# Graph attention with a feed-forward block: the neighbour maximum of layer two's softmax from broadcast logits instead of transposed ones

**Profiler page.** How to read it: one execution, slowest core, us unless ns; L and a number is a source line. 1 busy time by engine, 2 the same in 40 slices (tenths; PEclk the granted TensorE clock), 3 DMA queues, 4 the chain that set the end, 5 groups by cost and what they waited for, 6 DMA issues and landing times.

```text
span 2955.8 us, 50045 instructions
## 1 busy us (share of the span) xinstructions
PE 2834.1 (96%) x17738; PEld 2648.7 (90%) x17739; DVE 2185.1 (74%) x5871; ACT 1254.3 (42%) x2721; POOL 855.7 (29%) x1298
## 2 busy tenths in 40 slices
PE   8999999799999999999999789999999999999997
PEld 8999999699999999999999678888888888888886
DVE  5876754577776776767767488888888888888885
ACT  2332222333333333333333256565565565655652
POOL 1570075111101101011010143443444434434441
PEclk9999999799999999999999799999999999999999
DMA  5643344333323333233332444554554645545541
GB/s 184 199 145 132 130 131 155 138 107 121 118 100 116 114 116 117 99 124 110 113 118 73 136 129 124 134 151 122 141 141 124 158 121 137 150 117 151 135 106 41
DMA packets 150452, 375.10 MB, mean 127 GB/s; under 512 B 34870, under 2 KB 34886, under 8 KB 150191
## 3 DMA queue, kind: packets, MB, share of 16 engines
q1 hardware_dynamic: 87822, 246.67, 24.4%
q0 software_dynamic: 62368, 125.09, 17.8%
HBM read 268.79 MB, written 104.45 MB: 126 GB/s over the span
## 4 chain that ended last, share of the span: by engine, by line
PE 76%; DVE 11%; POOL 5%; issue 5%; ACT 3%; DMA 1%; POOLq 0%; ACTq 0%; DVEq 0%
PE banks L681 38%; PE bank L681 23%; PE banks L831 4%; PE banks L799 2%; PE banks L840 2%; DVE mixed L1582 2%; POOL stat_c L606 2%; DVE mixed L1560 2%; POOL stat_c L608 2%; ACT ffn_v L2054 1%; PE banks L693 1%; PE banks L989 1%; DVE ffn_v L1745 1%; ACT xn L2039 1%; PE bank L814 1%
## 5 line engine op out<-in xcount | busy, mean ns | idle before, releaser
L1947 ACT ACTIVATE hT_hi<-banks 128x512 fp32r<-128x512 f32 x316 | 171.3, 593 | 530.4 <-PE banks L840 530.2
L681 PE MATMUL banks<-w_hi,hT_lo 128*128 128x344 f32 x1264 | 328.5, 321 | 0.0
L681 PE MATMUL banks<-w_lo,hT_hi 128*128 128x344 f32 x1264 | 327.9, 320 | 0.0
L681 PE MATMUL banks<-w_hi,hT_hi 128*128 128x344 f32 x1264 | 327.5, 320 | 0.0
L1582 DVE SCALAR_TENSOR_TENSOR mixed<-banks,small_f,mixed 128x256 f32<-128x256 f32 x632 | 261.9, 477 | 82.4 <-PE banks L831 81.8
L1931 ACT ACTIVATE T<-HG,small_f 128x256 f32<-128x256 f32 x632 | 265.2, 497 | 119.1 <-DVE small_f L1548 119.1
L578 POOL DMA_INDIRECT HG<-table,slot_meta x158 | 158.0, 1000 | 508.3 <-DVE mixed L1574 461.9
L681 PE MATMUL bank<-wfc_hi,hT_hi 128*128 128x512 f32 x632 | 262.7, 416 | 7.5 <-DVE x L1721 5.6
L572 POOL DMA_INDIRECT G<-table,slot_meta x80 | 85.5, 1068 | 611.3 <-DVE GS_lo L1532 492.2
L1590 DVE SCALAR_TENSOR_TENSOR hT_lo<-banks,hT_hi 128x512 fp32r<-128x512 f32 x316 | 202.2, 681 | 71.1 <-ACT hT_hi L1947 71.0
L681 PE MATMUL bank<-wfc_hi,hT_lo 128*128 128x512 f32 x632 | 250.0, 396 | 0.0
(11 more groups left out here) (270 smaller groups left out, 7451.2 us busy)
## 6 DMA issues: line engine op xcount, KB each, us to landing
HG<-table SPq DMA_DIRECT2D x78, 1032.0 KB, 6.8
table<-rowa SPq DMA_DIRECT2D x79, 516.0 KB
table<-rowb SPq DMA_DIRECT2D x79, 516.0 KB, 2.7
xin<-bfc_bc POOLq DMA_DIRECT2D x79, 256.0 KB, 4.1
x<-fb_twice POOLq DMA_DIRECT2D x79, 256.0 KB, 11.2
xa<-in_x SPq DMA_DIRECT2D x39, 512.0 KB, 5.0
xin<-in_x SPq DMA_DIRECT2D x78, 256.0 KB, 3.0
out<-x SPq DMA_DIRECT2D x78, 256.0 KB, 2.6
```

Of the source, the lines that this page charges most:

```text
L681: ins = pe.matmul(o, l[:, k, :], r[:, k, a:z], start=(k == 0 and i == 0), stop=(k == last and i == 2), skip_group_check=True)
L1947: act.activation(hT[u][0][:, 4 * half:4 * half + 4, :].rearrange("p k n -> p (k n)"), bank[3 + half], ACT.Relu).then_inc(relu_hi, 1)
```

**Starting point.**

- median of 3 runs: 2951.76 us
- the profiled execution: 2957.47 us
- its span: 2955.8 us
- stage one, first products of stage two: 0 to 517 us, from 546 us
- stage two until stage three's first gather: 546 to 1664 us
- stage three: 1669 us to the end

**Reference program.**

```
def gat_conv(x, src, dst, W, a_src, a_dst, bias):
    h = (x @ W).reshape(n, H, C)                      # H = 4, C = 256
    al_s = jnp.einsum('nhc,hc->nh', h, a_src)
    al_d = jnp.einsum('nhc,hc->nh', h, a_dst)
    e = leaky_relu(al_s[src] + al_d[dst], 0.2)
    emax = segment_max(e, dst)
    w = exp(e - emax[dst])
    alpha = w / segment_sum(w, dst)[dst]
    return segment_sum(h[src] * alpha[:, :, None], dst) + bias
...
h = relu(gat_conv(x, src, dst, W1, a_src1, a_dst1, b1))
h = relu(gat_conv(h, src, dst, W2, a_src2, a_dst2, b2))
x = x + (h @ Wfc + bfc)
x = x + ffn(layernorm(x))
```

**Patch.** In stage two, for all pairs but the first, the maximum is made another way. ScalarE writes the slots' four logits from `G1` to a DRAM tensor of 128x4 numbers (`post`) and reads them back broadcast to all partitions into `slot_rows` (`fetch`): each partition, a node, then has all 128 slots' logits. VectorE makes `NM` from the transposed one-hot (`strangers`, nodes by slots), adds it to `slot_rows`, read with heads outside and slots inside, into `AM` (1024 numbers a partition), and takes the maximum of that (`maximum_of_rows`). The eight transposes of `AM` are gone from the iterations, and the four additions on ScalarE. The two transposes of `OH` move to after `turn_mixed(n, 0)` and are made for pair m; `target_values(n)` stands right behind `turn_mixed(s, 1)`. On VectorE `scale_low` moves ahead of `evict(s, 0)`. `slot_rows` takes the place of `fb2_sb` and so `fb2_twice` is made before stage two. The first pair and stage three keep the old way; `mask` there also waits for `edge_max`.

```diff
+        fb2_end = base.end
         fb2_sb = base.take("fb2_sb", [EX, D])
+        slot_rows = Space(nc, fb2_end).take("slot_rows", [P, P, HEADS])
...
+        AM_nodes = AM[:, :, :].rearrange("p h e -> p (h e)").rearrange("p (u h e) -> p u h e", u=2, h=HEADS)
...
+                def turn_onehot_alone(s):
+
+                    wait(pe, norm, 4 * s.Q)
+                    pe.wait_ge(onehot, s.Q + 1)
+                    for u, turned in ((0, maskedT), (1, onehotT)):
+                        pe.transpose(ohT_ps[:, u, :], OH[s.b][:, u * P:(u + 1) * P].bitcast(F32), ident[:, :]).then_inc(turned, 1)
...
+                pe.wait_ge(bias_in, 16 * 5)
+                pe.matmul(bank[7], ones_ex[:, :], fb2_sb[:, :], start=True, stop=True).then_inc(fb2_sum, 1)
                 total = overflow_total(pe)
+                pe.wait_ge(c_const, 1)
...
                 def fast_b():
                     prepare(pair_of(0, 0))
+                    turn_onehot_alone(pair_of(1, 0))
                     for q in range(PAIRS):
-                        s, n = pair_of(q, 0), pair_of(q + 1, 0)
+                        s, n, m = (pair_of(q + i, 0) for i in (0, 1, 2))
                         dense(s, 0, (0, 1))
                         if 1 in s.us:
                             aggregate(s, 1)
-                        dense(s, 0, (2,))
-                        if n:
-                            turn_masked(n)
-                        dense(s, 0, (3,))
+                        dense(s, 0, (2, 3))
                         if 1 in s.us:
                             turn_mixed(s, 1)
                         if n:
-                            turn_onehot(n)
-                        dense(s, 0, (4, 5))
-                        if n:
                             target_values(n)
-                        dense(s, 0, (6, 7))
+                        dense(s, 0, (4, 5, 6, 7))
                         if n:
                             sum_weights(n)
...
                         if n:
                             turn_mixed(n, 0)
+                        if m:
+                            turn_onehot_alone(m)
...
+                def strangers(s):
+
+                    v.wait_ge(onehotT_copied, s.Q + 1)
+                    v.wait_ge(masked, s.Q)
+                    v.tensor_scalar(NM[:, :], ohT[:, :, :].rearrange("p u e -> p (u e)"), -1.0, BIG, ALU.add, ALU.mult).then_inc(nomatch, 1)
+
+                def maximum_of_rows(s):
+
+                    v.wait_ge(rows_in, 16 * s.Q)
+                    v.wait_ge(nomatch, s.Q + 1)
+                    v.wait_ge(maskedT, s.Q)
+                    v.wait_ge(edge_max, s.Q)
+                    v.tensor_tensor(AM_nodes, slot_rows.rearrange("p e h -> p h e").unsqueeze(1).to_broadcast([P, 2, HEADS, P]),
+                                    NM[:, :].rearrange("p (u e) -> p u e", u=2).unsqueeze(2).to_broadcast([P, 2, HEADS, P]),
+                                    ALU.add).then_inc(masked, 1)
+                    v.wait_ge(masked, s.Q + 1)
+                    v.tensor_reduce(small[s.b].amax, AM_nodes, AX.X, ALU.max).then_inc(edge_max, 1)
...
                     for q in range(PAIRS):
                         s, n, m = (pair_of(q + i, 0) for i in (0, 1, 2))
+                        if n:
+                            maximum_of_rows(n)
                         if 1 in s.us:
                             mix(s, 1)
                         if n:
-                            maximum(n)
                             shifts(n)
                         if 1 in s.us:
                             relu_low(s, 1)
                         if n:
                             edge_logits(n)
+                            scale_low(n)
                         evict(s, 0)
                         if n:
-                            scale_low(n)
                             sums(n)
                             shares(n)
                             blend(n, 0)
                             mix(n, 0)
                         if m:
-                            match(m)
+                            match(m, alone_=True)
                         if n:
                             relu_low(n, 0)
+                        if m:
+                            strangers(m)
...
+                def post(s):
+
+                    act.wait_ge(g1_in[s.b], g1_count(s))
+                    wait(act, rows_in, 16 * (s.Q - 1))
+                    act.dma_start(rows_dram, G1[s.b][:, HC:HC + HEADS]).then_inc(posted, 16)
+
+                def fetch(s):
+
+                    act.wait_ge(posted, 16 * s.Q)
+                    act.wait_ge(masked, s.Q)
+                    act.dma_start(slot_rows.rearrange("p e h -> p (e h)"),
+                                  rows_dram.rearrange("e h -> (e h)").partition_broadcast(P)).then_inc(rows_in, 16)
...
                         if n:
                             targets(n)
+                        if m:
+                            post(m)
                         if 1 in s.us:
                             relu(s, 1)
-                        if n:
-                            spread(n)
+                        if m:
+                            fetch(m)
+                        if n:
                             weigh_own(n)
                             weigh(n)
                             scale_high(n)
...
                             relu(n, 0)
                         if m:
-                            mask(m)
+                            spread(m)
```

32 lines of the change are left out of this document (22 added, 10 removed).

**Effect.** Faster: a run takes 0.88% less time than it did.

| | before | changed |
|---|---|---|
| median of the runs | 2951.69 us (2950.91 to 2954.52), 4 runs | 2925.99 us (2922.39 to 2927.32), 4 runs |
| profiled execution, its span | 2957.47, 2955.8 us | 2922.39, 2920.6 us |
| ratio | | 0.9912 [0.99, 0.9925] |

The account below looks back on a forecast made before the run. TensorE, busy throughout stage two's steady state, was taken as the bound. Turns removed -33.9, wait +12.5 and start +1.3 gave -20.1 us, median 2951.8 to 2931.7 us; range 2915 to 2948.

Parts of the forecast that it names:

- The forecast case: Strided addition in stage two takes 2.16 us, TensorE waits 0.32 us an iteration, median 2931.7 us; chance 0.50.
- The turns removed, 33.9 us: Stage two, TensorE: dropping eight turns of AM saves 0.87 us in each of 39 iterations, 33.9 us.
- The addition, 2.16 us: Stage two, VectorE: the new strided addition of 1024 numbers a pair takes 2.16 us, sized from L1154's strided maximum.
- The first rival, the free read: Strided read costs nothing extra: addition 1.23 us, no TensorE wait at `target_values`, 2919.2 us; chance 0.30.
- The wait, 12.5 us: Stage two: TensorE waits 0.32 us at `target_values` for the fifth shift in each of 39 iterations, 12.5 us lost.
- Moved steps at no cost: Stage two: turns of OH and `target_values` only change place; `scale_low` ahead of `evict` leaves about 0.9 us spare; no cost.
- Start, +1.3 us: Start of stage two: the first product must follow the turns of pair 2's OH, 1.3 us lost once per launch.
- Transfers at no cost: `post` and `fetch` in stage two: the rows have 20 us to land, so the added transfers cost nothing.
- The rival that ends slower: Stage two: addition of 3.09 us makes a 1.25 us wait and late turns of `mixed`, +16 us, 2968 us; chance 0.10.

**Why the prediction was right.**

The forecast case came: an iteration of 27.74 us (27.8), no turn of AM in stage two behind the first pair, TensorE late at `target_values` and nowhere else, VectorE never idle for `rows_in`, 2926.0 us in a range of 2915 to 2948. The mechanism was right. That the forecast of 20.1 us lies near 25.7 is in part luck: the wait is 3.1 us too long in the sum, the moved turns of OH are 1.6 us that it lacks, and some 3 us of the medians lie in a stage that it leaves out.

- **The turns removed, 33.9 us.** Right. One turn in place of eight gives 0.76 us an iteration, seven eighths of 0.87. A turn taken from an engine without idle time was worth its whole distance.
- **The addition, 2.16 us: mis-sized.** It takes 1.99, so its strided part is (1.99 - 0.15) / 1024 = 1.80 ns a number, not 1.97. The row it came from, L1154, is a maximum of 2-byte numbers with a stride of 160 bytes. (L1289, which the prediction set beside it as a maximum read in order, is a sum in the code; the 1.04 ns a number that it gives is also what the additions have.) The estimate was right to take the slow side, though no row of the same kind stood behind its size: read in order the same instruction takes 1.22 us, and the 0.77 us between are the stride alone. The first rival, the free read, is refuted by that; the rule (N + 151) / 0.96 ns of the Trainium skill (VectorE: DVE Perf Modes, section on the TRN2 errata) gives 1.22 us, which is what the in-order read takes, and it is silent on a stride of 16 bytes that adds 0.77. The section Memory Cachelines (the Trainium skill, Advanced Engine Details and Errata) is borne out in direction by the same two numbers.
- **The wait, 12.5 us: mis-sized with it.** 0.32 less the 0.17 of the shorter addition is 0.15; measured are 0.16. Not foreseen was that the small product behind a wait takes 0.08 us more until the next one starts. 0.24 us an iteration makes 9.4 us in place of 12.5. The iteration gained 0.59 us; 0.87 - 0.24 is 0.63. The last 0.04 belongs to the turns of OH, which "cost nothing more" in the prediction: they cost 0.25 in the new place and free 0.21 in the old one, where from the turns of `mixed(s, 1)` to the small product it was 1182.47 - 1178.54 = 3.93 us and is 3.72 in the kernel with the small product moved back. That kernel, at 27.53 where 28.33 - 0.87 = 27.46 would be the whole gain, has a remainder of 0.07 without a wait, and 0.04 of it is this.
- **Moved steps at no cost.** Right as far as VectorE's idle time goes: 0.79 us left before `evict`. But the move of `target_values` was priced at nothing in itself, when it is what makes the wait: three microseconds later there is none.
- **Start, +1.3 us.** +1.44, and the kernel with the turns of OH behind the first product wins it back.
- **Transfers at no cost.** Right, with a quarter of the cover still. The other layout shows the limit: stored in 4-byte pieces they cost some 7 us in all.
- **The rival that ends slower** (the addition long enough to make `mixed` late) did not come. Its mechanism is the right one, though: with the maximum behind `mix` the wait grows to 2.19 us and the kernel is 3.4% slower.
- **Stage three** was not in the sum at all. The change leaves its code alone but for one wait of `mask`, and the profiled pair has it 12.8 us shorter. The runs show the two lengths of its iterations, that the long one goes with a root of 1.09 us beside `scale_low`, and that moving `match` takes those roots away and some of the time. They don't show why the mix of lengths differs between kernels with the same code there. The changed kernel had nearly the same mix twice, which speaks against chance. But the new stage two alone doesn't give it: the table has 36 to 41 us for the old stage two, 27 to 35 for most kernels with the new one, and 41 for the one with the maximum behind `mix`, which has the new one too. Whether and how the change causes it stays open. Without it the two executions differ by 22.4 us, 2.3 more than forecast.

**What to carry to other kernels.**

When one engine is busy all the time, as TensorE is here, an instruction taken from it is worth its start-to-start distance in full; what has to be worked out is the one meeting point at which the helper's new work comes late, to a tenth of a microsecond, and then whether the waiting step can be put a few products later. Price a strided read by a strided row of the trace, however far, and not by the count of numbers. And before turning a layout to suit an addition, look at what the turned store does to the other queues.

**What the runs showed of the hardware.**

- An addition of 1024 fp32 numbers a partition takes 1.22 us read in order and 1.99 us where one operand is 16 bytes from number to number.
- A store of 2 KB in 512 pieces of 4 bytes in place of 128 of 16, once in 28 us, raises the DMA engines' share from 0.38 to 0.59 at the same bytes and the landing of the 1032 KB load from 7.5 to 10.4 us, while its own queue's share goes from 1.2% to 1.3%.
- In the kernel where TensorE waits 2.2 us once in each iteration of otherwise unbroken products, its granted clock is at the lower of the two levels (0.50) for some 3 us behind the wait in every second iteration (mean of that iteration 0.95), which costs 1.5 us more; with the waits of 0.16 us of the changed kernel it is 1.00 over 1060 us of stage two.
- A GpSimd operation on one number a partition takes 0.34 us alone and up to 1.09 us beside VectorE's `scale_low`, which reads two operands from SBUF. The Trainium skill (SBUF — State Buffer, section on the two separate sides) says that the two engines share a pair of ports, which a VectorE instruction with two inputs in SBUF or a GpSimd instruction that reads SBUF holds to its end while the other waits. The windows agree with it in direction. They don't in size: the long root takes 0.75 us more than alone, where one of `scale_low`'s four instructions, the longest that it would wait for by that rule, takes 0.42. No run measured it by itself.
